# The transpose of x1 moved from DMA to TensorE, in a fused attention and FFN kernel

### Which function is being tuned?

```python
paths = sigmoid(x @ Wp + bp)                    # (B, H, T, 5)
agree = pq * pk + (1 - pq) * (1 - pk)
sim = cumprod(agree, -1).sum(-1) / 5            # causal, then softmax
ctx = softmax(sim) @ (x @ Wv)
x = layernorm(x + ctx @ Wo)                     # x1 below
h = silu(x @ wg.T) * (x @ wu.T)                 # wg, wu: 768 x 256
x = layernorm(x + h @ wd.T)
```

### What was edited?

x1 in f32 is transposed by TensorE into a `misc` buffer, one group of four 128x128 tiles per 128 columns of width (`k`, two per half batch). ScalarE copies the buffer to the f16 high part, and VectorE subtracts that from the buffer to make the low part. The DMA transposes and the untransposed parts are gone, and `x1T_hi` and `x1T_lo` have the layout (width block, token). The table is also reordered: the transposes of the second half go from step 4 to step 6 with their own slots, gate pairs 6 to 11 of the second half move one step later or are spread anew, the feature transposes move from steps 13 and 15 to steps 15 and 16, a down projection moves from step 14 to 15, and in the ending the transposes stand between the two down projections.

```diff
@@ -67,7 +67,7 @@
         return [("hid_hi", d, n), ("hid_lo", d, n)]
 
     def turn_x1(d, c):
-        return [("split_x1", d, c)]
+        return [(kind, d, c, k) for k in range(KD) for kind in ("turn_x1", "split_x1")]
 
     def turn_f(d, g, c):
         return [("turn_f", d, g, c), ("phi", d, g, c)]
...
@@ -89,21 +89,21 @@
     BETWEEN = {
         0: [("stack", 0, 1)] + down(-1, 0, 0),
         1: down(-1, 0, 1) + norm(1, -1, 0),
-        2: vz(1, 0, 1) + [("apply", 1, -1, 0), ("store", -1, 0)],
+        2: vz(1, 0, 1, 2) + [("apply", 1, -1, 0), ("store", -1, 0)],
         3: project(-1, 1) + norm(0, -1, 1),
-        4: vz(1, 2, 3, 4) + [("load_x", 0), ("apply", 0, -1, 1), ("bias", 1, 0)] + turn_x1(-1, 1) + [("squash", 1, 0)],
-        5: vz(1, 5),
-        6: vz(1, 6, 7) + gate_pair(-1, 6) + [("load_xT", 2), ("features", 1, 0), ("bias", 1, 1), ("squash", 1, 1)],
-        7: gate_pair(-1, 7) + halves(-1, 6),
-        8: gate_pair(-1, 8) + halves(-1, 7) + [("features", 1, 1)],
-        9: gate_pair(-1, 9) + halves(-1, 8),
-        10: gate_pair(-1, 10) + halves(-1, 9),
-        11: project(0, 0) + halves(-1, 10) + norm(0, 0, 0),
-        12: gate_pair(-1, 11) + halves(-1, 11) + [("apply", 0, 0, 0)],
-        13: turn_f(1, 0, 0),
-        14: turn_x1(0, 0) + down(-1, 1, 0),
-        15: turn_f(1, 0, 1),
-        16: down(-1, 1, 1) + norm(1, -1, 1) + [("phi_store", 1, 0)],
+        4: vz(1, 3, 4, 5) + [("load_x", 0), ("apply", 0, -1, 1), ("bias", 1, 0), ("squash", 1, 0)],
+        5: vz(1, 6, 7) + [("features", 1, 0)],
+        6: turn_x1(-1, 1) + [("load_xT", 2), ("bias", 1, 1), ("squash", 1, 1), ("features", 1, 1)],
+        7: gate_pair(-1, 6),
+        8: gate_pair(-1, 7) + halves(-1, 6),
+        9: gate_pair(-1, 8) + halves(-1, 7),
+        10: gate_pair(-1, 9) + halves(-1, 8),
+        11: project(0, 0) + halves(-1, 9) + norm(0, 0, 0),
+        12: gate_pair(-1, 10) + [("apply", 0, 0, 0)],
+        13: gate_pair(-1, 11) + halves(-1, 10),
+        14: turn_x1(0, 0) + halves(-1, 11),
+        15: turn_f(1, 0, 0) + down(-1, 1, 0),
+        16: turn_f(1, 0, 1) + down(-1, 1, 1) + norm(1, -1, 1) + [("phi_store", 1, 0)],
         17: gate_pair(0, 0),
         18: [("stack", 1, 0)] + gate_pair(0, 1) + halves(0, 0) + [("apply", 1, -1, 1), ("store", -1, 1)],
         19: gate_pair(0, 2) + halves(0, 1),
...
@@ -130,7 +130,7 @@
         return ([("weigh", b, NS - 3)] + gate_pair(b, 2) + [("weigh", b, NS - 2), ("weigh", b, NS - 1)] + halves(b, 2)
                 + [("normalise", b, NQ - 1)] + gate_pair(b, 3) + halves(b, 3) + gate_pair(b, 4) + halves(b, 4)
                 + project(b, 1) + norm(0, b, 1) + gate_pair(b, 5) + halves(b, 5) + [("apply", 0, b, 1)]
-                + turn_x1(b, 1) + down(b, 0, 0) + down(b, 0, 1)
+                + down(b, 0, 0) + turn_x1(b, 1) + down(b, 0, 1)
                 + gate_pair(b, 6) + norm(1, b, 0) + gate_pair(b, 7) + halves(b, 6) + gate_pair(b, 8) + halves(b, 7)
                 + gate_pair(b, 9) + halves(b, 8) + gate_pair(b, 10) + halves(b, 9) + gate_pair(b, 11) + halves(b, 10)
                 + halves(b, 11) + [("apply", 1, b, 0), ("store", b, 0)]
...
@@ -168,7 +168,6 @@
         13: [("features", 1, 1)],
         14: turn_x1(0, 0) + [("weights", 3)],
         15: turn_f(1, 0, 0),
-        16: turn_f(1, 0, 1) + [("phi_store", 1, 0)],
     }
 
     def attention(s):
...
@@ -196,7 +195,7 @@
 
     MISC, misc_uses, turn = {}, [0] * 6, 0
     for at, (what, *n) in enumerate(PLAN):
-        if what in ("paths", "scale", "vz", "turn_f", "project", "gate", "up", "down"):
+        if what in ("paths", "scale", "vz", "turn_f", "project", "turn_x1", "gate", "up", "down"):
             k = turn % (2 if at < ENDING else 6)
             MISC[(what, *n)] = (k, misc_uses[k])
             misc_uses[k] += 1
...
@@ -230,10 +229,8 @@
         den_inv = sb("den_inv", [P, CH], F32)
         acc = sb("acc", [P, 4, CH], F32)
         x1 = sb("x1", [P, NT, D], F32)
-        x1_hi = sb("x1_hi", [P, TC, D], F16)
-        x1_lo = sb("x1_lo", [P, TC, D], F16)
-        x1T_hi = sb("x1T_hi", [P, NT, KD, P], F16)
-        x1T_lo = sb("x1T_lo", [P, NT, KD, P], F16)
+        x1T_hi = sb("x1T_hi", [P, KD, T], F16)
+        x1T_lo = sb("x1T_lo", [P, KD, T], F16)
 
 
         WN = KD * F
...
@@ -382,19 +376,6 @@
                                      phi_dram[r, g * P:(g + 1) * P, cols].rearrange("(h p) n -> p h n", p=NF))\
                             .then_inc(done, 16)
 
-            def turn_x1_parts(b, c):
-
-                half = NC * b + c
-                if b >= 1:
-
-                    k, n = MISC["up", b - 1, M1 * (c + 1) - 1]
-                    sp.wait_ge(misc_filled[k], n + 1)
-                for part, ready, turned, done in ((x1_hi, x1_hi_ready, x1T_hi, x1T_hi_in),
-                                                  (x1_lo, x1_lo_ready, x1T_lo, x1T_lo_in)):
-                    sp.wait_ge(ready, half + 1)
-                    sp.dma_start(turned[:, TC * c:TC * (c + 1), :, :].rearrange("p t k n -> p (t k) n"),
-                                 part[:, :, :].rearrange("p t n -> p (t n)"), transpose=True).then_inc(done, 16)
-
             def store_half(b, c, s):
                 sp.wait_ge(ln_done, TC * len(NORM) + 2 * (s + 1))
                 tiles = slice(TC * c + 2 * s, TC * c + 2 * s + 2)
...
@@ -531,13 +510,11 @@
                     act.activation(probs[:, s % P_SLOTS, 2 * p:2 * p + 2, off:CH],
                                    slot[p][:, :, off:CH], ACT.Exp).then_inc(slot_drained[p], 1)
 
-            def x1_high(b, c):
-                half = NC * b + c
-                act.wait_ge(ln_done, TC * (NORM[0, b, c] + 1))
-                if half >= 1:
-                    act.wait_ge(x1T_hi_in, 16 * half)
-                    act.wait_ge(x1_lo_ready, half)
-                act.activation(x1_hi[:, :, :], x1[:, TC * c:TC * (c + 1), :], ACT.Copy).then_inc(x1_hi_ready, 1)
+            def x1_high(b, c, k2):
+                k, n = MISC["turn_x1", b, c, k2]
+                act.wait_ge(misc_filled[k], n + 1)
+                act.activation(x1T_hi[:, k2, CH * c:CH * (c + 1)], misc[k][:, :],
+                               ACT.Copy).then_inc(x1T_hi_ready, 1)
 
             def gate_tanh(b, n):
                 k, u = MISC["gate", b, n]
...
@@ -712,13 +689,12 @@
                     dve.tensor_scalar(row, row, mv[:, t, 0:1], rstd[:, t:t + 1],
                                       ALU.subtract, ALU.mult).then_inc(ln_done, 1)
 
-            def x1_low(b, c):
-                half = NC * b + c
-                dve.wait_ge(x1_hi_ready, half + 1)
-                if half >= 1:
-                    dve.wait_ge(x1T_lo_in, 16 * half)
-                dve.tensor_tensor(x1_lo[:, :, :], x1[:, TC * c:TC * (c + 1), :], x1_hi[:, :, :],
-                                  ALU.subtract).then_inc(x1_lo_ready, 1)
+            def x1_low(b, c, k2):
+                k, n = MISC["turn_x1", b, c, k2]
+                cols = slice(CH * c, CH * (c + 1))
+                dve.wait_ge(x1T_hi_ready, KD * (NC * b + c) + k2 + 1)
+                dve.tensor_tensor(x1T_lo[:, k2, cols], misc[k][:, :], x1T_hi[:, k2, cols],
+                                  ALU.subtract).then_inc(misc_drained[k], 1)
 
             def hidden(b, n):
                 at = GATES * b + n
...
@@ -957,17 +933,26 @@
                                        start=(g == 0), stop=(g == NG - 1))
                 mm.then_inc(misc_filled[k], 1)
 
+            def turn_x1(b, c, k2):
+                pe.wait_ge(ln_done, TC * (NORM[0, b, c] + 1))
+                k = claim("turn_x1", b, c, k2)
+                for t in range(TC):
+                    mm = pe.transpose(misc[k][:, t * P:(t + 1) * P],
+                                      x1[:, TC * c + t, k2 * P:(k2 + 1) * P], ident[:, :])
+                mm.then_inc(misc_filled[k], 1)
+
             def gate_up(what, b, n, parts):
                 w = ("gate", "up").index(what)
                 c, m = divmod(n, M1)
                 if w == 0 and m == 0:
-                    pe.wait_ge(x1T_hi_in, 16 * (NC * b + c + 1))
-                    pe.wait_ge(x1T_lo_in, 16 * (NC * b + c + 1))
+                    for k2 in range(KD):
+                        k, u = MISC["turn_x1", b, c, k2]
+                        pe.wait_ge(misc_drained[k], u + 1)
                 k = claim(what, b, n)
                 terms = [(a, e, d) for e in range(parts) for d in range(KD) for a in (x1T_hi, x1T_lo)]
                 for at, (a, e, d) in enumerate(terms):
                     mm = pe.matmul(misc[k][:, :], w_parts[:, w, e, d * F + m * P:d * F + (m + 1) * P],
-                                   a[:, TC * c:TC * (c + 1), d, :], start=(at == 0), stop=(at == len(terms) - 1))
+                                   a[:, d, CH * c:CH * (c + 1)], start=(at == 0), stop=(at == len(terms) - 1))
                 mm.then_inc(misc_filled[k], 1)
 
             def down(b, c, s, parts):
...
@@ -1002,6 +987,8 @@
                         weigh(*n)
```

(5 more changed lines are left out.)

### Where does the old version spend its time?

The page is one execution under the profiler, slowest core; times in us unless marked ns, Lnnn a source line. Parts: engine busy times, 40 slices in busy tenths (PEclk is TensorE's granted clock), DMA queues, the critical chain, the costliest instruction groups (busy, mean ns, idle before and its releaser), DMA issues.

```text
span 828.0 us, 14242 instructions
## 1 busy us (share of the span) xinstructions
PE 786.7 (95%) x5442; PEld 381.5 (46%) x5442; DVE 609.6 (74%) x1081; ACT 453.8 (55%) x705; POOL 292.3 (35%) x266
## 2 busy tenths in 40 slices
PE   6998999999999999999999999999999999799976
PEld 5452364443644445443644436444554435244343
DVE  2768876699667976789666996679767897558667
ACT  1655645667365655657456673656556574365422
POOL 0202342336224262244423362242622444134324
PEclk9999999999999999999999999999999999899999
DMA  7842555044720826125540437207260255301011
GB/s 226 198 126 77 127 138 144 1 95 95 194 77 1 179 74 157 50 51 129 142 139 1 108 83 193 77 1 179 77 153 1 52 127 139 91 1 27 26 26 53
DMA packets 81301, 79.39 MB, mean 96 GB/s; under 512 B 37712, under 2 KB 60496, under 8 KB 81232
## 3 DMA queue, kind: packets, MB, share of 16 engines
q1 hardware_dynamic: 81232, 78.46, 37.8%
HBM read 53.28 MB, written 16.78 MB: 85 GB/s over the span
## 4 chain that ended last, share of the span: by engine, by line
PE 56%; DVE 23%; issue 9%; ACT 5%; DMA 3%; SPq 1%; POOL 1%; DVEq 0%; POOLq 0%; ACTq 0%
PE slot L909 9%; PE ctx_ps L932 9%; PE misc L969 9%; PE misc L982 7%; PE misc L883 7%; PE misc L955 6%; DVE acc L629 6%; PE den_ps L938 5%; DVE work L730 4%; ACT probs L531 4%; DVE x L712 4%; DVE acc L626 3%; DVE work L738 1%; DMA xT_sb<-in_xT_dram 1%; SPq L381 1%
## 5 line engine op out<-in xcount | busy, mean ns | idle before, releaser
L531 ACT ACTIVATE probs<-slot 128x1024 f32<-128x1024 f32 (+3 forms) x384 | 290.2, 808 | 256.0 <-PE slot L909 236.5
L460 POOL TENSOR_SCALAR_AFFINE_SELECT probs<-probs 128x512 f32<-128x512 f32 x128 | 143.2, 1119 | 210.1 <-ACT probs L531 210.0
L474 POOL TENSOR_TENSOR work<-work 128x512 f16<-128x512 f32 x96 | 116.8, 1217 | 163.6 <-ACT work L551 163.6
L932 PE MATMUL ctx_ps<-probs,vz_sb 128*32 128x512 f32 (+3 forms) x1536 | 164.7, 501 | 2.6 <-DVE ctx_raw L639 2.6
L909 PE MATMUL slot<-query_stack,key_stack 128*128 128x512 f16 (+3 forms) x768 | 160.0, 329 | 4.5 <-ACT probs L531 3.9
L969 PE MATMUL misc<-x1T_hi,w_parts 128*128 128x512 f16 x358 | 138.5, 387 | 9.3 <-DVE phi_lo L606 3.8
L969 PE MATMUL misc<-x1T_lo,w_parts 128*128 128x512 f16 x358 | 138.2, 386 | 0.0
L909 PEld LDWEIGHTS slot<-query_stack,key_stack 128*128 128x128 f16 x768 | 56.3, 98 | 164.1 <-issue 119.3
L730 DVE SCALAR_TENSOR_TENSOR work<-work,misc 128x512 f32<-128x512 f32 x90 | 61.5, 683 | 66.3 <-ACT work L545 65.5
L629 DVE TENSOR_TENSOR acc<-acc,probs 128x1536 f32<-128x1536 f32 (+3 forms) x60 | 95.0, 1584 | 0.6 <-POOL probs L460 0.5
L938 PE MATMUL den_ps<-probs,ones 128*32 128x512 f32 (+3 forms) x800 | 82.5, 484 | 0.0
(11 more groups left out here) (75 smaller groups left out, 707.6 us busy)
## 6 DMA issues: line engine op xcount, KB each, us to landing
key_stack<-phi_dram SPq DMA_DIRECT2D x56, 256.0 KB, 5.8
query_stack<-phi_dram SPq DMA_DIRECT2D x56, 256.0 KB, 6.3
x_sb<-in_x_dram SPq DMA_DIRECT2D x8, 1024.0 KB, 5.4
out_dram<-x SPq DMA_DIRECT2D x15, 512.0 KB, 4.1
xT_sb<-in_xT_dram SPq DMA_DIRECT2D x7, 1024.0 KB, 5.0
phi_dram<-phi_hi SPq DMA_DIRECT2D x14, 256.0 KB, 2.0
phi_dram<-phi_lo SPq DMA_DIRECT2D x14, 256.0 KB, 2.3
key_stack<-phi_dram SPq DMA_DIRECT2D x16, 128.0 KB, 3.1
```

Of the source, the lines that this page charges most:

```text
L460: pool.affine_select(out=tile, in_=tile, compare_op=ALU.is_ge, fill=0.0, base=0, pattern=[[0, 4], [1, P]], channel_multiplier=-1).then_inc ...
L474: pool.tensor_tensor(hid_lo[:, n % M1, :], hid[:, n % HSLOTS, :], hid_hi[:, n % M1, :], ALU.subtract).then_inc(hid_lo_ready, 1)
L531: act.activation(probs[:, s % P_SLOTS, 2 * p:2 * p + 2, off:CH], slot[p][:, :, off:CH], ACT.Exp).then_inc(slot_drained[p], 1)
L932: mm = pe.matmul(ctx_ps[32 * k:32 * k + 32, off:CH], vz_sb[:, b % 2, j, 32 * h:32 * h + 32], probs[:, s % P_SLOTS, k, off:CH], start=first ...
```

### How fast was the old version?

| what | before |
|---|---|
| median of three runs | 828.33 us |
| profiled execution: time, span | 829.72 us, 828.0 us |
| TensorE matmul (PE) busy | 786.7 us, 95% |
| VectorE (DVE) busy | 609.6 us, 74% |
| ScalarE (ACT) busy | 453.8 us, 55% |
| GpSimd (POOL) busy | 292.3 us, 35% |
| mean granted TensorE clock | 0.989 |
| DMA, mean rate | 96 GB/s |

### What was predicted before the run?

The prediction took TensorE to bound the kernel: 828.3 + 17.9 (transposes) - 6 (last batch) - 3 (ending) + 3 (new waits) = 840 us, stated as 839 because some transposes fall into idle time; range 832 to 847 us.

### Did it help?

New time over old: 1.0173, so slower.

The kernel after takes 843.76 us (median of four runs, 843.50 to 843.93), the kernel before 829.03 us in the same session. The record has six more executions of the kernel after, 840.81 to 845.38 us. The ratio is 1.0173, with a 95% interval of 1.0149 to 1.0197: slower by 14.7 us. The profiled execution of the kernel after took 842.06 us, span 840.2 us, so the two spans differ by 12.2 us.

A forecast was written before the change was run, and what follows sets the result against it.

The forecast's parts named there:

- the side: The whole kernel comes out slower, chance 0.87; faster by over 0.3% had 0.08, within 0.3% 0.05.
- main step: Between 300 and 500 us TensorE is busy 198.38 of 200 us, so added work lengthens the run almost one for one.
- the cost that the forecast had meant: The transposes added to TensorE, 32 groups of 0.56 us, lengthen the run by 17.9 us.
- 32 groups at 0.56 us are paid in line: 16 half batches with two groups of four f32 transposes each hold TensorE 0.56 us per group, adding 17.9 us.
- ScalarE and VectorE have slack: Both engines do about the work they did, in smaller pieces read from PSUM, and have slack; no time added.
- new waits come to 3 us: Two misc buffers also carry transposes until ScalarE and VectorE read them: 0.2 us of waits per half batch, an estimate.
- 6 us in the last batch: Gap after the DMA transpose, 712 to 725 us: 6 us come back, idle time and low clock together.
- 3 us in the ending: From 790 to 810 us, one down projection runs behind the transposes, and about 3 us come back.
- nothing at the start: The start, 60 to 100 us with 3.97 us of TensorE idle time, was left as it is.

### Why the time came out as forecast, and the reason did not

The forecast was 839 us and the kernel took 843.8 us, against 829.0 before: the side and nearly the size were right. Its main step was wrong.

**Main cause.** In the kernel after, each steady batch is 3.62 us longer (100.18 against 96.56 us), and VectorE's order of work sets that length. The low part of x1 now releases the PSUM buffers and the gate, and it stood behind VectorE's normalise chain in step 6 (low part begun at 437.13 us, while its first high part was ready at about 436.1) and behind a 1.94 us addition in step 14. Three kernels show it. With a quarter, the whole and double the transposes on TensorE, and the same work on ScalarE and VectorE, the time was 843.4, 843.8 and 843.9 us. The six steady batches took 601.1, 601.1 and 601.2 us: TensorE was busy in them for 579.75, 587.13 and 596.20 us, and idle for 21.37, 13.97 and 4.96 us. So TensorE waited in just the time in which it did not transpose.

Moving VectorE's work shows it from the other side. With the chain's tail, the features and the addition put behind the low part, and no work taken out, the kernel took 834.3 us, 9.5 us less, and a steady batch 99.0 us. Now TensorE's own work is the limit, for doubling the transposes in that kernel cost 12.7 us. What is left over the kernel before (834.3 against 829.4 us in that session) is the cost that the forecast had meant: in the six steady batches 12.2 us more of busy time and 2.5 us more of waits, less the gains at start and end. So a batch has two limits, TensorE's work (about 99.0 us) and VectorE's order (100.2 us), and the longer one counts.

**That 32 groups at 0.56 us are paid in line, 17.9 us, because TensorE is 99% busy, failed as a reason.** The busy time per group was nearly right (0.53 us over 24 groups). But a full TensorE in the profile before says nothing of the engine that will read the new work's output. Four times fewer transposes, or twice as many, changed nothing. Only once VectorE's work stood behind the low part were they paid in line.

**That ScalarE and VectorE have slack was the false premise under it.** VectorE is busy 74% of the run before, and that is an average. In step 6 of the kernel after it worked almost without a gap from 434.14 us until the low part was done at 438.41 us, while TensorE waited 0.84 us. The work did not grow (607.2 us after, 609.6 before); its place in the queue became critical. Before, the low part was made in step 4, and it and its DMA had until step 6, where the gate stood. After, transposes and low part stand in step 6 and the gate directly behind, in step 7.

**That new waits come to 3 us was mis-sized.** TensorE's idle time in the six steady batches grew by 9.05 us (4.92 to 13.97).

**The gains were real, and one was left out.** Expected were 6 us in the last batch, 3 us in the ending and nothing at the start, with the cost of the transposes counted apart. Measured with it were 4.1, 3.1 and 2.3 us. At 0.53 us for each of the four, two and two groups there (2.1, 1.1 and 1.1 us), the gains are 6.2, 4.2 and 3.4 us. The last batch had waited for the DMA transpose (3.23 us and 1.29 us of idle time after it) and then ran eight gate matmuls in 3.57 us at a granted clock of 0.50, in place of 1.89 us at 1.00. With the transposes on TensorE in the last batch and ending alone the kernel took 824.2 us against 830.0: faster than before. The DMA's latency was exposed there and TensorE had room.

The gain at the start has another source. From the timeline of the kernel before, all engines, first batch:

```profile
76.17 1.23 SPq L395 DMA_TRANSPOSE x1T_lo<-x_lo  x1
...
80.13 0.75 DVE L606 SCALAR_TENSOR_TENSOR phi_lo<-misc,feat_scale,phi_hi 128x512 f16<-128x512 f32 x1
...
81.03 0.59 PE L969 MATMUL misc<-x1T_hi,w_parts 128*128 128x512 f16 x1 [3.77 <-DVE phi_lo L606]
```

TensorE idled 3.77 us ahead of the first gate matmul. The DMA transpose of the low part was issued at 76.17 us, and the slowest of the 16 landed 3.8 us after its issue, so this one was there by about 80.0 us. The gate began at 81.03 us, right behind VectorE's phi_lo, which emptied a PSUM buffer. The eight gate matmuls then ran at a granted clock of 0.50. In the kernel after, the first gate matmul also began at 81.04 us, but without a wait and at full clock. That the new places of the feature transposes did this fits, but no run tested it alone.

**The sum came out near by luck, as two errors met.** 17.0 us of busy time (32 x 0.53) and 9.05 us of waits, less 13.8 us of gains, make 12.3 us, which is the difference of the two spans (12.2 us). The forecast had 17.9, 3 and 9: it put the waits 6 us too low and the gains nearly 5 us too low.

The Trainium skill, "TensorE: Matmul & The Clock Gate", Part 4 (PE-mode transpose), says that a transpose on TensorE lands in PSUM and needs a copy by VectorE afterwards. The trace agrees, with the work split over two engines: each group was followed by 0.60 us on ScalarE (the copy to the high part) and 0.68 us on VectorE (the subtraction for the low part). What set the time was not the length of these two but what stood ahead of the subtraction on VectorE.

### What carries over to other kernels?

Before moving work to a full engine, ask which engine must read its result, and what stands in that engine's queue just then: 74% busy over the run can be 100% at the one place that counts. A quarter and double of the suspected cost is the cheapest test whether it is paid at all; if neither moves the time, look for who waits beside it, relieve that, and double the cost again. And where one path hides a latency in the steady state but not at the end of the run, let each stage have its own: here that was the only version faster than the kernel before.

### What did the runs show of the hardware beyond that?

- Matmul records overlap. An f32 transpose of 128x128 has a record of 0.273 us, but eight in a row took 1.04 us and sixteen 1.94 us, so one costs 0.11 us in line. The Trainium skill, "TensorE: Matmul & The Clock Gate", Part 4 (PE-mode transpose), gives about 275 ns for a bf16 one in a kernel. The length of the f32 record here is the same, and the cost in line is less than half of it.
- Waits close together were followed by a low clock. In the kernel with the transposes on TensorE and the old order of work, two waits for VectorE of 2.00 and 1.55 us, 0.6 us apart, were followed in two batches by 24 down matmuls in 5.30 us and 4.38 us, against 2.78 us at full clock. The granted clock was 0.50 from 380.18 to 385.50 us and 0.63 from 484.80 to 489.20 us; from 370 to 378 us, up to the end of the first of these waits, it was 1.00. In the kernel after, a single wait of 0.84 us was followed by a granted clock of 1.00 (438.50 to 442.00 us).
- The same work after the same gap can be given another clock. In the ending TensorE waited 2.80 us for GpSimd both in the kernel after and in the one with the change in its last batch and ending alone, and then ran the same number of matmuls (132). The first took 28.07 us at a mean granted clock of 0.95, the second 30.18 us at 0.90:

The busy time in that stretch, first of the kernel after, then of the kernel with only its end changed:

```profile
812.13:840.20 28.07, 20.05 (x132) 12.76 (x132) 20.59 (x46) 8.01 (x14) 9.49 (x9) 0.95 0.12 39
```

```profile
791.92:822.10 30.18, 21.59 (x132) 13.91 (x132) 20.70 (x46) 8.11 (x14) 9.50 (x9) 0.90 0.11 37
```

What decides between the two stays open. It makes up the 2.1 us by which the ending of the kernel with only its end changed was longer than that of the kernel after (62.60 against 60.50 us).
